# A causal mask moved from GpSimd's selects on the exponentials to TensorE's score accumulation

## The chip, the cores and the metric

The kernel runs on one core of one Trainium2 chip. The metric is device microseconds for one execution, as the median of several runs; before the change it is 1072.28 us (three runs, 1069.42 to 1074.27). A separate execution was profiled, and all rows shown here are from it. Engines are named as in the profile: PE is TensorE (PEld its weight loads), DVE is VectorE, ACT is ScalarE, POOL is GpSimd, SP is SyncE.

## The reference

Two transformer layers over 8 sequences of 512 tokens with 128 features, in float32. Each layer normalises, runs causal attention with 16 heads of 8 features, adds it, normalises again, runs a mixture of 8 experts and adds that. Layer 0 has 4 groups of keys and values and sends each token to one expert; layer 1 has a latent of 32 features, rotary positions and two experts a token. The part that the change touches is the mask of the softmax, the same in both layers:

```python
att = jnp.einsum('bsgmd,btgd->bgmst', q, k) / scale
causal = jnp.triu(jnp.ones((s, s), bool), 1)
att = jnp.where(causal, -jnp.inf, att)
att = jax.nn.softmax(att, axis=-1)
ctx = jnp.einsum('bgmst,btgd->bsgmd', att, v).reshape(b, s, DIM)
```

## The kernel before, in words

**Attention of one batch.** Queries and keys are split into three bf16 parts and stacked as rows, 48 for a head, so that one bf16 matmul gives scores as precise as float32; two heads (a pair) lie in the two halves of the partitions, rows 0 to 63 and 64 to 127. A batch is worked in four quads of four heads.

First come the maxima of every query row (`max`, L1258 to L1277 of TensorE's list): scores with queries on the partitions, to which masks are added in PSUM, then VectorE's maximum over them (L1557). The mask there is two matmuls of 64 columns a head: identity columns as weights (`ident_up`, L1274, and `ident_low`, L1276) and a 64 x 64 triangle of -3e38 as the moving side, once for each half of the 128 x 128 diagonal block. Four further rows of the stacks (`MASKROWS`) mask the quarter of the block that is wholly above the diagonal. The maxima are turned, split, parked in DRAM and loaded as three further rows of the query stack (`m_hi`, `m_mid`, `m_park`, `m_load`), so that a score comes out with its maximum subtracted.

Then the scores again, now with keys on the partitions (`score`, L1295). A quad has 8 blocks of keys by queries, packed in five units of two PSUM banks; a unit holds one or two blocks (`UNITS`, L52). ScalarE takes the exponential of a unit (L1503) into one of 10 slots of `scratch` (`EXPD`). GpSimd then zeroes what lies above the diagonal with `affine_select` (L1156), four selects a quad, each over four diagonal blocks of 128 x 128; `MASKS` says after which units. TensorE's `values` step (L1313, in two parts) multiplies the exponentials with the values, and a column of ones gives the sum; it waits on the count of selects (`masked`, L1304). ScalarE copies the result (L1399), TensorE turns it (`normalise`, L1323), VectorE divides (L1667). An exponential may only be written when the values of the quad two before have been read (L1501).

**Experts.** For each half of the batches the route is chosen on VectorE, then GpSimd scatters the rows to their expert's slots with indirect DMAs (L1167, 16 a burst in layer 0, 32 in layer 1), SP fetches slots and weights, and TensorE multiplies (L1381 and L1391). In layer 0 GpSimd gathers the results back (L1185); in layer 1 they are sent with scatters (L1175). Attention of the following batches runs among the experts.

**What sets the order.** A planner (`Timetable` and `Plan`) writes one list for each engine. Every step has a due time (from `FIRST_SCORES`, `LENGTHS`, `SCATTER` and the like, L74 to L94) and a cost on each engine (`PARTS`, L300). `make_orders` (L580) takes again and again the step that could start earliest by these costs, the due time deciding between equals; `needs` (L396) says what a step depends on. Each engine executes its list in order, so a step that waits holds everything listed behind it. GpSimd's list holds the selects, scatters, gathers, row statistics (L1120) and the last of the three splits (L1137, L1146); SP's list holds the DMAs.

GpSimd's part and the wait of the values are these:

```python
u = s.uses[0]
pool.wait_ge(read[u.bank], u.after)
units, stride, offs = MASKS[s.y]
first = 2 * SEQ * (s.slot - units + 1)
for off in offs:
    diag = scratch[:, first:first + 4 * stride].rearrange("p (x n) -> p x n", x=4)[:, :, off:off + P]
    pool.affine_select(out=diag, in_=diag, compare_op=ALU.is_ge, fill=0.0, base=0, pattern=[[0, 4], [1, P]],
                       channel_multiplier=-1).then_inc(masked, 1)
```

```python
pe.wait_ge(masked, MASKS_A_QUAD * (s.n // 2) + (MASKS_A_QUAD if s.y else 1))
```

Of the kernel before, what the change touches and what calls it, by code (L numbers as in the profile page):

```python
# [12 lines left out]
P = 128  # L13
# [42 lines left out]

MASKS = {1: (2, SEQ, (0,)), 3: (2, SEQ, (0, 384)), 4: (1, 256, (0,))}
MASKS_A_QUAD = 4

C_ID, C_FIRST, C_ONE, C_RANK, C_THR, C_SLOT, C_HALF = 0, 128, 256, 264, 272, 288, 328  # L60
C_TOKEN = 332
C_ALL = C_TOKEN + GT
M_UP, M_LOW, M_MASK, M_TRI, MASK_COLS = 0, 128, 256, 320, 448

# [12 lines left out]
FIRST_PREP = 8.0  # L77
FIRST_SCORES = 68.19
AHEAD = (92.93, 87.27)
LAG = 3.0  # L80
LENGTHS = (40.17, 37.6, 37.54, 35.9, 45.3, 45.3, 45.24, 41.35, 44.0, 44.0, 44.0, 45.86, 34.5, 37.66, 38.0, 37.51)
GAP = 0.29
HURRY = ((30.0, 30.0), (-4.49, 32.6))
SCATTER = ((1.8, 1.1), (2.08, 2.55))
EXPERTS_AFTER = ((6.0, 8.92), (12.95, 21.95))
SLOT = ((2.47, 2.51), (2.97, 1.57))
COMBINE = ((3.01, 2.0), (1.91, 0.67))
W1_COLS = (2 * FFN, FFN + FCH + DIM)
# [3 lines left out]
KEPT = 32  # L92
W1_AHEAD = 5.15
SEND_LAG = (70.0, 5.0)  # L94
# [162 lines left out]
def schedule():  # L257
# [50 lines left out]
    "m_park": (("sp", 0.5),), "m_load": (("sp", 1.0),),  # L308
    "score": (("pe", 0.27), ("act", 0.95), ("pool", 0.65)), "values": (("pe", 1.2), ("act", 0.52)),
    "normalise": (("pe", 0.5), ("dve", 0.5)), "turn_ctx": (("pe", 0.55), ("act", 0.52)), "project": (("pe", 1.1), ("dve", 0.62)),  # L310
# [24 lines left out]
class Plan:  # L335
# [18 lines left out]
    def parts(self, s):  # L354
        parts = (PARTS_L1 if s.layer else PARTS).get(s.kind) or PARTS[s.kind]
        if s.kind == "max":
            return PARTS_MAX[s.y[0]]
        if s.kind == "norm" and s.x == "lat":
            return (("act", 1.2), ("pool", 1.1))
        if s.kind == "values":  # L360
            return (("pe", 1.45), *parts[1:]) if s.y else (("pe", 0.95),)
        if s.kind == "score":
            return tuple((e, us * len(MASKS[s.y][2]) if e == "pool" else us) for e, us in parts if e != "pool" or s.y in MASKS)
        if s.kind == "second" and s.layer == 0 and s.x % OUT_GROUP != OUT_GROUP - 1 and s.x != SLOTS[s.layer] - 1:
            return parts[:2]
        if s.kind == "stacks" and s.layer == 0:
            return (("sp", 3.0),)
        return parts
# [27 lines left out]
    def needs(self, s, engine):  # L396
# [87 lines left out]
        if s.kind == "values":  # L484
# [3 lines left out]
            if y == 0:  # L488
                return ready + done("pool", of("score", layer, b, x, 1))
            return done("pool", of("score", layer, b, x, 3), of("score", layer, b, x, 4))  # L490
        if s.kind == "normalise":
# [207 lines left out]
def two_layers(nc, d):  # L699
    with ExitStack() as ctx:  # L700
# [3 lines left out]
        def sem(name):  # L704
            return ctx.enter_context(nc.semaphore(name))
# [11 lines left out]
        ident_up, ident_low = masks_bf[:, M_UP:M_UP + P], masks_bf[:, M_LOW:M_LOW + P]  # L717
        mask = masks_bf[:, M_MASK:M_MASK + P // 2]
        tri_bf = masks_bf[:, M_TRI:M_TRI + P]
# [92 lines left out]
        rs_made, stats_made = sem("rs_made"), sem("stats_made")  # L812
        lat_scaled, lo_made, summed, max_lo, masked = sem("lat_scaled"), sem("lo_made"), sem("summed"), sem("max_lo"), sem("masked")

# [295 lines left out]
        def _(pool):  # L1110
# [4 lines left out]
            for s in plan.order("pool"):  # L1115
# [31 lines left out]

                elif s.kind == "score":

                    u = s.uses[0]  # L1150
                    pool.wait_ge(read[u.bank], u.after)
                    units, stride, offs = MASKS[s.y]
                    first = 2 * SEQ * (s.slot - units + 1)
                    for off in offs:
                        diag = scratch[:, first:first + 4 * stride].rearrange("p (x n) -> p x n", x=4)[:, :, off:off + P]
                        pool.affine_select(out=diag, in_=diag, compare_op=ALU.is_ge, fill=0.0, base=0, pattern=[[0, 4], [1, P]],  # L1156
                                           channel_multiplier=-1).then_inc(masked, 1)

                elif s.kind == "scatter":
# [29 lines left out]
        def _(pe):  # L1189
# [7 lines left out]
            for s in plan.order("pe"):  # L1197
# [88 lines left out]
                elif s.kind == "score":  # L1286
# [4 lines left out]
                    for n, (x, j, off) in enumerate(UNITS[s.y]):  # L1291
                        pair = 2 * quad + x
                        for k in range(2):
                            rows = slice(64 * k, 64 * k + MAXROWS)
                            ins = pe.matmul(bank[u.bank + k][:, off:off + SEQ - j * P], k_stack[i][rows, k_of(layer, pair), j * P:(j + 1) * P],  # L1295
                                            q_stack[i][rows, pair, j * P:SEQ], start=True, stop=True)
                    ins.then_inc(full[u.bank], 1)

                elif s.kind == "values":
# [3 lines left out]

                    pe.wait_ge(masked, MASKS_A_QUAD * (s.n // 2) + (MASKS_A_QUAD if s.y else 1))  # L1304
                    if s.y == 0:
                        if quad == 0:
                            pe.wait_ge(*values_ready(layer, b))
                        room(u)
                    for j in ((0,), (1, 2, 3))[s.y]:
                        for c in range(4):  # L1310
# [501 lines left out]
def constants():  # L1812
# [7 lines left out]
    masks[:, M_LOW:M_LOW + P] = p[None, :] == half[:, None] + P // 2  # L1820
    masks[:, M_MASK:M_MASK + P // 2] = np.where(p[None, 0:P // 2] > half[:, None], NEG, 0.0)
    masks[:, M_TRI:M_TRI + P] = p[:, None] < p[None, :]
    c[:, C_FIRST:C_FIRST + P] = p[None, :] % GT != 0
# [53 lines left out]
```

## Time and profile before

| what | value |
|---|---|
| median of three runs | 1072.28 us |
| profiled execution | 1075.46 us |
| its span, first to last instruction | 1073.7 us |
| mean granted TensorE clock | 0.912 of full speed |
| busy: PE, DVE, ACT, POOL | 929.5, 688.3, 617.0, 480.1 us |
| instructions | 26677 |

The span is what the trace covers; the profiled execution's own time lies 1.8 us above it. Busy is the time in which an engine has an instruction under way; TensorE's matmuls are pipelined, so its busy time is not time at its peak. The granted clock has two levels, 1.2 and 2.4 GHz, and a figure between 0.5 and 1 is a mean over a stretch. The stages lie as follows: attention of layer 0 starts at some 62 us; the two expert stages of layer 0 run from about 268 to 363 and 518 to 615 us, those of layer 1 from about 849 us on. The last select is at 882 us, and what comes after the last attention is experts only.

### The profile page before, as it was taken

The numbers are of one execution on the slowest core, as the hardware profiler recorded it, in microseconds if no ns is written. First come the engines' busy times: TensorE is split into PE (matmuls) and PEld (weight loads), VectorE is DVE, ScalarE is ACT, GpSimd is POOL, SyncE is SP. The second block draws the span as 40 slices with busy tenths as digits, with TensorE's granted clock in tenths as the row PEclk, the third lists the DMA queues.
The fourth block names the chain that finished last, engine by engine and source line by source line (L and its number), as shares of the span: only waits on it lengthen the run. The fifth ranks groups of instructions, "written<-read, shape, count | busy, mean of one in ns | idle before, by whom it ended". The sixth has DMA issues, their size and how long they took to land.

```text
span 1073.7 us, 26677 instructions
## 1 busy us (share of the span) xinstructions
PE 929.5 (87%) x9732; PEld 619.4 (58%) x9732; DVE 688.3 (64%) x1480; ACT 617.0 (57%) x1148; POOL 480.1 (45%) x646
## 2 busy tenths in 40 slices
PE   4788898978999988996999988998888998889972
PEld 2444454534887644453778744554435568879971
DVE  2786878788545896979546689889866514211134
ACT  4157687662454576663454468766556875446640
POOL 3033433345111386337221187444785343766741
PEclk9768999996999998888999999888888999999995
DMA  6635323316676426227556313532441145777875
GB/s 147 158 84 159 99 67 80 89 53 196 197 203 189 123 72 173 66 59 207 175 177 174 87 35 93 126 93 63 157 99 52 25 119 141 203 215 231 247 238 148
DMA packets 142874, 142.86 MB, mean 133 GB/s; under 512 B 35036, under 2 KB 121116, under 8 KB 142588
## 3 DMA queue, kind: packets, MB, share of 16 engines
q1 hardware_dynamic: 136156, 127.61, 43.5%
q0 software_dynamic: 6592, 13.55, 3.9%
q8 instruction: 82, 1.34, 0.5%
q14 instruction: 44, 0.36, 0.1%
HBM read 100.31 MB, written 45.95 MB: 136 GB/s over the span
## 4 chain that ended last, share of the span: by engine, by line
PE 56%; DVE 13%; POOL 9%; issue 7%; ACT 6%; DMA 6%; SPq 1%; DVEq 0%; POOLq 0%; ACTq 0%
PE psum L1381 14%; PE psum L1313 11%; PE psum L1391 10%; DVE neg_max L1557 7%; POOL sorted_in L1167 5%; PE psum L1295 5%; PE psum L1271 4%; ACT scratch L1503 4%; POOL scratch L1156 2%; PE psum L1323 2%; PE psum L1241 2%; PE psum L1205 1%; POOL gathered L1185 1%; DMA gathered<-sorted_out,rows_of 1%; DMA scratch<-returned 1%
## 5 line engine op out<-in xcount | busy, mean ns | idle before, releaser
L1557 DVE TENSOR_REDUCE neg_max<-psum 128x2 f32<-128x768 f32 (+3 forms) x352 | 382.4, 1120 | 79.6 <-PE psum L1276 78.2
L1503 ACT ACTIVATE scratch<-psum 128x1024 f32<-128x1024 f32 x320 | 318.5, 1024 | 102.2 <-PE psum L1295 100.7
L1156 POOL TENSOR_SCALAR_AFFINE_SELECT scratch<-scratch 128x512 f32<-128x512 f32 x256 | 159.3, 640 | 324.2 <-ACT scratch L1503 323.6
L1313 PE MATMUL psum<-scratch,values 128*32 128x512 f32 (+3 forms) x2048 | 182.1, 482 | 14.1 <-POOL scratch L1156 11.9
L1381 PE MATMUL psum<-rows_t,w_now 128*128 128x128 f32 x1360 | 177.0, 281 | 9.4 <-DMA w_now<-in_w 6.5
L1271 PE MATMUL psum<-k_stack,q_stack 52*128 52x128 bf16 (+3 forms) x1024 | 150.3, 330 | 32.3 <-DVE neg_max L1557 20.9
L1381 PEld LDWEIGHTS psum<-rows_t,w_now 128*128 128x128 f32 x1360 | 163.5, 195 | 17.4 <-issue 8.5
L1295 PE MATMUL psum<-q_stack,k_stack 55*128 55x512 bf16 (+3 forms) x1024 | 128.3, 321 | 24.4 <-ACT scratch L1503 10.2
L1391 PE MATMUL psum<-w,hidden_t 128*128 x992 | 138.5, 284 | 7.1 <-DVE w L1554 5.7
L1391 PEld LDWEIGHTS psum<-w,hidden_t 128*128 128x128 f32 x992 | 123.1, 195 | 17.4 <-issue 17.0
L1539 ACT ACTIVATE hidden_t<-psum,w_now 128x128 f32<-128x128 f32 x312 | 88.9, 369 | 69.6 <-PE psum L1381 63.2
L1271 PEld LDWEIGHTS psum<-k_stack,q_stack 52*128 52x128 bf16 x1024 | 53.1, 98 | 98.5 <-issue 39.6
L1167 POOL DMA_INDIRECT sorted_in<-xn_half,rows_of x96 | 93.2, 971 | 33.9 <-issue 26.0
L1175 POOL DMA_INDIRECT returned<-w,goes_to x78 | 75.1, 963 | 72.0 <-DVE w L1554 52.6
L1313 PEld LDWEIGHTS psum<-scratch,values 128*32 128x32 f32 x2048 | 59.0, 117 | 83.6 <-issue 52.9
L1274 PE MATMUL psum<-masks_bf 64*128 64x64 bf16 x1024 | 98.5, 204 | 0.0
L1276 PE MATMUL psum<-masks_bf 64*128 64x64 bf16 x1024 | 96.0, 197 | 0.0
L1399 ACT ACTIVATE ctx_raw<-psum 128x512 f32<-128x512 f32 x64 | 38.2, 596 | 88.3 <-PE psum L1313 88.0
L1554 DVE TENSOR_TENSOR w<-psum,w_now 128x128 f32<-128x128 f32 x78 | 22.4, 293 | 102.1 <-PE psum L1391 95.5
L1295 PEld LDWEIGHTS psum<-q_stack,k_stack 55*128 55x128 bf16 x1024 | 36.8, 97 | 84.7 <-issue 39.6
L1276 PEld LDWEIGHTS psum<-masks_bf 64*128 64x128 bf16 x1024 | 56.9, 106 | 32.5 <-issue 10.0
L1274 PEld LDWEIGHTS psum<-masks_bf 64*128 64x128 bf16 x1024 | 54.5, 101 | 3.9 <-issue 0.5
(122 smaller groups left out, 1069.8 us busy)
## 6 DMA issues: line engine op xcount, KB each, us to landing
w_now<-in_w SPq DMA_DIRECT2D x78, 322.0 KB, 3.5
w_now<-in_w SPq DMA_DIRECT2D x46, 512.0 KB, 4.7
q_stack<-q_parts SPq DMA_DIRECT2D x64, 192.0 KB, 4.2
q_parts<-q_parts SPq DMA_DIRECT2D x16, 384.0 KB, 2.8
k_stack<-k_parts SPq DMA_DIRECT2D x32, 192.0 KB, 3.7
rows_in<-sorted_in SPq DMA_DIRECT2D x18, 258.0 KB, 3.9
sorted_in<-in_empty_rows SPq DMA_DIRECT2D x8, 516.0 KB, 5.5
q_parts<-q_parts SPq DMA_DIRECT2D x16, 256.0 KB, 3.1
```

What stands on the lines that cost most here:

```text
L1156: pool.affine_select(out=diag, in_=diag, compare_op=ALU.is_ge, fill=0.0, base=0, pattern=[[0, 4], [1, P]], channel_multiplier=-1).then_inc ...
L1167: pool.indirect_dma_start(sorted_in[s.layer][g][:, :], bass.IndirectOffsetOnAxis(ap=rows_of[g][k][:, t:t + 1], axis=0), xn_half[:, t, 0:wi ...
L1271: pe.matmul(out[:, j * width:end], q_stack[i][rows, pair, t * P:(t + 1) * P], k_stack[i][rows, k_of(layer, pair), 0:width], start=True, st ...
L1274: pe.matmul(out[:, end - P:end - P // 2], ident_up[half, :], mask[half, :], start=False, stop=False)
L1276: ins = pe.matmul(out[:, end - P // 2:end], ident_low[half, :], mask[half, :], start=False, stop=True)
L1295: ins = pe.matmul(bank[u.bank + k][:, off:off + SEQ - j * P], k_stack[i][rows, k_of(layer, pair), j * P:(j + 1) * P], q_stack[i][rows, pai ...
L1313: ins = pe.matmul(bank[u.bank][CW * c:CW * c + CW, j * P:SEQ], values[batch_of(s) % 3][:, j, col:col + CW], p[:, c % 2, off:off + SEQ - j ...
L1381: ins = pe.matmul(bank[v.bank][:, c * P:(c + 1) * P], w1_now[layer][w.slot][:, n * FFN + c * P:n * FFN + (c + 1) * P], rows)
L1391: ins = pe.matmul(bank[u.bank][:, 0:P], hidden_t[h.slot][:, k * P:(k + 1) * P], w2[layer][:, bass.ds(e, 1), k * DIM:(k + 1) * DIM].rearran ...
L1503: act.activation(expd[s.slot], psum[:, u.bank:u.bank + 2, :], ACT.Exp, scale=SCALE).then_inc(read[u.bank], 1)
L1539: ins = act.activation(hidden_t[s.slot][:, c * P:(c + 1) * P], bank[u.bank][:, c * P:(c + 1) * P], ACT.Relu, bias=w[:, FFN + c:FFN + c + 1])
L1557: return dve.tensor_reduce(out=out, in_=in_, axis=AX, op=op, negate=negate)
```

## The change

The selects are gone, and with them the semaphore `masked`, the tables `MASKS` and `MASKS_A_QUAD` and the POOL part of the `score` step. Each score block gets four more matmuls of 64 columns, two for each of the two heads: the weights are the identity columns that the maxima use, the moving side is a transposed triangle `mask_t`, and they accumulate in PSUM on the diagonal block (the first 128 columns of the score block). The constants gain 64 columns of masks. The values wait on the exponential of the last unit that they read. The planner's cost of a score on TensorE goes from 0.27 to 0.33 or 0.39, its POOL part is gone, and some of the due-time numbers differ.

```diff
-MASKS = {1: (2, SEQ, (0,)), 3: (2, SEQ, (0, 384)), 4: (1, 256, (0,))}
-MASKS_A_QUAD = 4
+VALUES = (((0,), 1), ((1, 2, 3), 4))
...
-M_UP, M_LOW, M_MASK, M_TRI, MASK_COLS = 0, 128, 256, 320, 448
+M_UP, M_LOW, M_MASK, M_MASK_T, M_TRI, MASK_COLS = 0, 128, 256, 320, 384, 512
...
-FIRST_SCORES = 68.19
+FIRST_SCORES = 63.2
 AHEAD = (92.93, 87.27)
 LAG = 3.0
-LENGTHS = (40.17, 37.6, 37.54, 35.9, 45.3, 45.3, 45.24, 41.35, 44.0, 44.0, 44.0, 45.86, 34.5, 37.66, 38.0, 37.51)
-GAP = 0.29
-HURRY = ((30.0, 30.0), (-4.49, 32.6))
-SCATTER = ((1.8, 1.1), (2.08, 2.55))
-EXPERTS_AFTER = ((6.0, 8.92), (12.95, 21.95))
+LENGTHS = (40.4, 37.9, 37.8, 37.72, 49.4, 49.4, 49.4, 45.5, 42.9, 42.9, 42.9, 44.8, 34.5, 37.66, 38.0, 37.51)
+GAP = -0.77
+HURRY = ((30.0, 30.0), (-4.49, 35.97))
+SCATTER = ((0.96, 1.1), (1.98, 2.55))
+EXPERTS_AFTER = ((8.59, 5.4), (12.95, 21.95))
 SLOT = ((2.47, 2.51), (2.97, 1.57))
-COMBINE = ((3.01, 2.0), (1.91, 0.67))
+COMBINE = ((2.94, 1.74), (2.69, 0.67))
...
-W1_AHEAD = 5.15
+W1_AHEAD = 4.57
...
-    "score": (("pe", 0.27), ("act", 0.95), ("pool", 0.65)), "values": (("pe", 1.2), ("act", 0.52)),
+    "score": (("pe", 0.27), ("act", 0.95)), "values": (("pe", 1.2), ("act", 0.52)),
...
-            return tuple((e, us * len(MASKS[s.y][2]) if e == "pool" else us) for e, us in parts if e != "pool" or s.y in MASKS)
+            return (("pe", 0.33 if s.y in (0, 1) else 0.39), parts[1])
...
-                return ready + done("pool", of("score", layer, b, x, 1))
-            return done("pool", of("score", layer, b, x, 3), of("score", layer, b, x, 4))
+                return ready + done("act", of("score", layer, b, x, 1))
+            return done("act", of("score", layer, b, x, 4))
...
-                elif s.kind == "score":
-
-                    u = s.uses[0]
-                    pool.wait_ge(read[u.bank], u.after)
-                    units, stride, offs = MASKS[s.y]
...
-                            ins = pe.matmul(bank[u.bank + k][:, off:off + SEQ - j * P], k_stack[i][rows, k_of(layer, pair), j * P:(j + 1) * P],
-                                            q_stack[i][rows, pair, j * P:SEQ], start=True, stop=True)
+                            pe.matmul(bank[u.bank + k][:, off:off + SEQ - j * P], k_stack[i][rows, k_of(layer, pair), j * P:(j + 1) * P],
+                                      q_stack[i][rows, pair, j * P:SEQ], start=True, stop=False)
+
+                        for lower, columns in enumerate((ident_up, ident_low)):
+                            first = off + lower * P // 2
+                            for k in range(2):
+                                half = slice(64 * k, 64 * k + 64)
+                                ins = pe.matmul(bank[u.bank + k][:, first:first + P // 2], columns[half, :], mask_t[half, :], start=False,
+                                                stop=bool(lower))
...
-                    pe.wait_ge(masked, MASKS_A_QUAD * (s.n // 2) + (MASKS_A_QUAD if s.y else 1))
+                    v = units[VALUES[s.y][1]].uses[0]
+                    pe.wait_ge(read[v.bank], v.after)
...
+    masks[:, M_MASK_T:M_MASK_T + P // 2] = np.where(p[None, 0:P // 2] < half[:, None], NEG, 0.0)
```

## Rows read from the trace of the kernel before

**Rows 1.** Windows: stretch, length, busy PE PEld DVE ACT POOL, clock, DMA share, GB/s.

```profile
62.00:225.00 163.00, 145.27 (x1888) 76.34 (x1892) 127.81 (x233) 122.17 (x188) 63.30 (x105) 0.94 0.37 96
...
268.00:372.00 104.00, 102.77 (x1029) 83.14 (x1029) 60.01 (x121) 53.11 (x79) 19.36 (x31) 1.00 0.60 175
...
518.00:615.00 97.00, 96.58 (x929) 79.67 (x928) 57.62 (x106) 45.15 (x66) 14.93 (x23) 1.00 0.55 162
```

**Rows 2.** The page's part on the chain that ended last, shares of the span.

```profile
PE 56%; DVE 13%; POOL 9%; issue 7%; ACT 6%; DMA 6%; SPq 1%; DVEq 0%; POOLq 0%; ACTq 0%
PE psum L1381 14%; PE psum L1313 11%; PE psum L1391 10%; DVE neg_max L1557 7%; POOL sorted_in L1167 5%; PE psum L1295 5%; PE psum L1271 4%; ACT scratch L1503 4%; POOL scratch L1156 2%; PE psum L1323 2%; PE psum L1241 2%; PE psum L1205 1%; POOL gathered L1185 1%; DMA gathered<-sorted_out,rows_of 1%; DMA scratch<-returned 1%
```

**Rows 3.** The page's costliest groups: the selects.

```profile
L1156 POOL TENSOR_SCALAR_AFFINE_SELECT scratch<-scratch 128x512 f32<-128x512 f32 x256 | 159.3, 640 | 324.2 <-ACT scratch L1503 323.6
```

**Rows 4.** The timeline around the first burst of scatters, engine by engine.

```profile
236.85 1.17 POOL L1167 DMA_INDIRECT sorted_in<-xn_half,rows_of  x1 [1.39 <-DVE rows_of L1765]
...
256.03 0.96 POOL L1167 DMA_INDIRECT sorted_in<-xn_half,rows_of  x1 [0.30 <-issue]
...
257.39 1.80 POOL L1156 TENSOR_SCALAR_AFFINE_SELECT scratch<-scratch 128x512 f32<-128x512 f32 x3
...
259.25 2.79 PE L1313 MATMUL psum<-scratch,values 128*32 128x384 f32 x24 [0.77 <-POOL scratch L1156]
...
262.11 0.60 ACT L1399 ACTIVATE ctx_raw<-psum 128x512 f32<-128x512 f32 x1 [17.73 <-PE psum L1313]
...
249.10 11.47 DVE L1557 TENSOR_REDUCE neg_max<-psum 128x2 f32<-128x1024 f32 x11 [0.37 <-PE psum L1276]
```

**Rows 5.** Windows of the three bursts, and of all attention (columns as in rows 1).

```profile
236.00:268.00 32.00, 24.80 (x280) 12.70 (x272) 27.05 (x37) 7.93 (x15) 19.30 (x22) 0.68 0.58 177
500.00:516.00 16.00, 9.49 (x117) 4.54 (x115) 10.55 (x22) 2.38 (x7) 12.11 (x15) 0.68 0.42 115
757.00:830.00 73.00, 60.70 (x680) 31.86 (x680) 52.41 (x90) 41.85 (x58) 52.27 (x65) 0.82 0.39 104
...
62.00:912.00 850.00, 765.35 (x8393) 476.44 (x8393) 611.75 (x1253) 525.88 (x861) 378.29 (x530) 0.92 0.42 117
```

**Rows 6.** Third burst: first scatter, chain at its end; windows of L1156, of L1167.

```profile
757.21 1.08 POOL L1167 DMA_INDIRECT sorted_in<-xn_half,rows_of  x1 [2.31 <-DVE rows_of L1765]
...
815.51 4.39 DMA sorted_in<-xn_half,rows_of
...
821.78 2.63 DMA q_stack<-max_parts_out
...
757.00:817.00 60.00, 12.48 (x21) 0.83 0.43 116
...
914.00:955.00 41.00, 30.72 (x32) 0.96 0.73 205
```

**Rows 7.** Pieces of the chain, 179 to 193 us: start, us, what, matmuls.

```profile
179.84 1.43 PE psum L1313 x24
...
181.61 0.22 PE psum L1295 x4
...
182.05 0.99 PE psum L1313 x8
...
191.91 0.06 PE psum L1271 x2
191.97 0.03 PE psum L1274 x2
...
192.38 1.00 PE psum L1313 x8
```

**Rows 8.** Who waited for whom: us in total, times, longest.

```profile
ACT scratch L1503 <- PE psum L1295: 100.7, 99, 8.8
...
PEld psum L1381 <- DMA w_now<-in_w: 6.7, 1, 6.7
```

**Rows 9.** A piece of the chain among the gathers, 642 us.

```profile
642.80 1.23 POOL scratch L1156 x2
```

More of the change, by code:

```diff
@@ L717, in two_layers @@
         ident_up, ident_low = masks_bf[:, M_UP:M_UP + P], masks_bf[:, M_LOW:M_LOW + P]
-        mask = masks_bf[:, M_MASK:M_MASK + P // 2]
+        mask, mask_t = (masks_bf[:, x:x + P // 2] for x in (M_MASK, M_MASK_T))
         tri_bf = masks_bf[:, M_TRI:M_TRI + P]
@@ L812, in two_layers @@
         rs_made, stats_made = sem("rs_made"), sem("stats_made")
-        lat_scaled, lo_made, summed, max_lo, masked = sem("lat_scaled"), sem("lo_made"), sem("summed"), sem("max_lo"), sem("masked")
+        lat_scaled, lo_made, summed, max_lo = sem("lat_scaled"), sem("lo_made"), sem("summed"), sem("max_lo")
         rows_set = sems("rows_set", STACKS)
@@ L1146, in _ @@
                     pool.tensor_tensor(max_parts[:, 2, :], max_rest[:, :], max_parts[:, 1, :], ALU.subtract).then_inc(max_lo, 1)
-                elif s.kind == "score":
-                    u = s.uses[0]
-                    pool.wait_ge(read[u.bank], u.after)
-                    units, stride, offs = MASKS[s.y]
[L1153 to L1157, printed above, removed]
                 elif s.kind == "scatter":
@@ L1308, in _ @@
                         room(u)
-                    for j in ((0,), (1, 2, 3))[s.y]:
+                    for j in VALUES[s.y][0]:
                         for c in range(4):
```

## The prediction

> **What bounds the kernel now.** I began with the windows by stage. In the attention stages no engine is full: from 62 to 225 us TensorE is busy 145 of 163 us, VectorE 128 and ScalarE 122, at a mean granted clock of 0.94. In the two expert stages of the first layer TensorE is full, 102.8 of 104 and 96.6 of 97 us [rows 1]. The chain of work that ended last, read next, is TensorE for 56% and GpSimd for 9%; the selects (L1156) hold 2% of it, some 20 us, the scatters (L1167) 5% [rows 2]. So GpSimd is busy little yet long on the chain, and the question is where. The costliest groups say what it waits for: 256 selects of 640 ns, with 324 us of idle time before them until ScalarE's exponentials are there [rows 3]. GpSimd executes in order, so whatever is listed behind a select waits too, and a select listed behind a burst of scatters waits for the burst.
>
> That happens in three stretches. In the first, 16 scatters run from 236.85 to 257.0 us, and three selects come after them at 257.39. TensorE's values of the waiting quad start at 259.25, behind the selects, and ScalarE's next piece is at 262.11 after 17.73 us without work, since the ring of exponentials is full until values are done [rows 4]. TensorE goes on with the maxima of the next batch, but from 236 to 268 us it is busy only 24.8 of 32, at a clock of 0.68; from 500 to 516, the second burst, 9.5 of 16, also at 0.68; from 757 to 830, the third, 60.7 of 73, at 0.82 [rows 5]. The third differs: its 32 scatters take from 757.2 us to the last one's start at 815.5, and among them 21 selects (the last as the window closes) take 12.5 us. Later 32 scatters with no select among them run within a window of 41 us [rows 6].
>
> **What the change costs.** A score block's masks become two pairs of 64-column matmuls, each pair in two row halves. Eight blocks a quad and 64 quads make 512 blocks, so 1,024 pairs (2,048 matmuls, as many as the maxima have at L1274 and L1276). Their price stands in the chain: four short heads of the maxima, each one pair of 128 columns (0.06) and two mask pairs, take from 191.91 to 192.38 us [rows 7]; (0.47 - 4 x 0.06) / 8 is 0.029 us a pair, weight loads included. So 1,024 x 0.029 = 30 us at the full clock. At the mean of 0.92 over 62 to 912 us [rows 5] it is 32 us.
>
> Here a rule speaks against the change. The rows show 24 matmuls in 0.47 us, or 20 ns each [rows 7]. The Trainium skill, page "TensorE: Matmul & The Clock Gate", section "Wait — 56ns, not 53.3ns?", says that starts of matmuls never come closer than about 25 ns, however few their columns. By that, 2,048 would cost an estimated 51 us instead of 30; the rows of matmuls paired in row halves do not agree with it.
>
> How much lies on the path? Values take 0.99 + 1.43 us a quad [rows 7], 155 us in all, and L1313 holds 11% of the chain, 118 us [rows 2]. Scores stream 512 columns in 0.22 us [rows 7]; at 2,560 columns a quad this is 70 us, and L1295 holds 5%, 54 us. So about three quarters of TensorE's attention work is on the path, and the mask pairs stand in the middle of it: 0.75 x 32 = 24 us. The three stretches are 121 of 850 us, 14%, and there TensorE has room, which leaves **20 us**. The ends are 17 (56%, TensorE's share of the chain, of 30) and 32 (all). The exponentials start later by 0.03 to 0.12 us a unit; ScalarE waits 99 times for scores already [rows 8], so this is the same cost seen from the other side, not a second one.
>
> **What it gives back.** The 256 selects go, and with them the waits. Values now wait for the last exponential itself. What is late next is this exponential, which needs its score; behind the wait on TensorE stand the next scores and maxima, as before.
> - First burst: its end does not move, as the first scatter waits for VectorE's places (the releaser in its row [rows 4]). Values and scores run during it instead of after it. TensorE's 7.2 idle us are then filled, and the experts that follow keep it full, so work done early is time saved: **7**. The ends are 2 (only the three selects, 1.80 us [rows 4]) and 12 (a part of what the half clock costs too).
> - Second burst: 6.5 us idle, so **6**, between 2 and 9.
> - Third burst: the scatters end up to 12.5 us earlier. The chain goes from the last one's landing to SP, whose fetch of rows waits for it, and on to the load of maxima listed behind that fetch, for which the next scores wait [rows 6]. TensorE has 12.3 us idle to pull work into: **10**, between 4 and 13.
> - The gathers that end an expert stage run on GpSimd among selects; a piece such as the 1.23 us at 642.80 is on the chain [rows 9]. I put a fifth of the 20 us of selects on the chain here, an estimate: **4**, between 0 and 6.
> - GpSimd's splits and row statistics no longer stand behind selects that wait: **2**, between 0 and 3; mostly TensorE and VectorE end last where they are used.
>
> The longer masks array (512 columns for 448) and its cast cost some tenths of a microsecond at the start; I take nothing.
>
> **The order.** The diff also changes the planner's costs and due times, so steps change places in every engine's list, fetches on SP's queue among them. No row prices that. The nearest is a late fetch: TensorE waits once 6.7 us for an expert's weights [rows 8]. One such wait more or less is the bound, 6.7 either way; I take 0, as nothing in the trace gives the sign.
>
> Sum: 20 - (7 + 6 + 10 + 4 + 2) = -9 us. The profiled execution took 1075.46 us, 1.8 more than its span, and is 3.2 us above the median of 1072.28. Taken from the median, this is **1063 us**.
>
> **Rivals.**
> 1. VectorE takes over. In the first burst VectorE is not idle: eleven maxima in a row run from 249.10 for 11.47 us [rows 4]. If maxima set the pace after the burst too, the values pulled ahead only leave TensorE idle later, and the first two bursts return 2 us each. Then 20 - (2 + 2 + 10 + 4 + 2) = 0: 1072. Against it: from 268 us on VectorE is busy 60 of 104 us, TensorE 102.8 [rows 1].
> 2. TensorE takes over, and the kernel gets slower. It is the fullest engine. In the attention stages every mask pair then stands ahead of an exponential that is waited for; all 32 us count, and only the 20 us of selects on the chain come back: +12, **1084**. For it: 145 of 163 us busy [rows 1]. Against it: TensorE's idle time in the bursts [rows 5]. It decides if the bursts and gathers return less than 27 us at this cost, counting 0.5% as slower.
> 3. The pairs do not run as pairs. Behind a score of up to 512 columns the two halves might not start together, and a pair costs twice: 60 us for 30, 40 on the path, against 29: +11, 1083. The price in the chain speaks against it [rows 7]. The floor that the Trainium skill states would act in the same direction.
> 4. The masks hide better and the bursts give all: 17 - (12 + 9 + 13 + 6 + 3) = -26, 1046. The low clocks speak for it [rows 5]: with work in hand the clock may not fall.
> 5. The order costs a wait of weights: 1070; or the change comes out near 1067 to 1075 in some other way.
>
> **How the numbers follow.** About 0.5%, 5.4 us, can be told from no change: faster is under 1066.9, slower over 1077.6. Forecast 0.42 (0.38 of it faster, 0.04 same), rival 1 0.18 (0.15 same, 0.03 slower), rival 2 0.14, rival 3 0.05, rival 4 0.16, rival 5 0.05 (0.01 faster, 0.02 same, 0.02 slower). That makes 0.55 faster, 0.21 same, 0.24 slower. The forecast's own range, from the ends of the returns, is 1055 to 1068. To hold 8 in 10 the range must take in rival 1, most of rival 4 and the lower half of rival 2: 1047 to 1081.
>
> **What would show it.** GpSimd's busy time falls by some 159 us to 320. Mask pairs in the score step cost 0.03 us in the chain; 0.06 at the full clock would prove rival 3. The third run of 32 scatters ends within 48 us of its first. ScalarE's gap of 17.7 us in the first burst is gone and the clock there is above 0.8; if the gap stays, with VectorE ahead of it, rival 1 is right. If L1295 and its masks grow by 25 us or more in the chain with the bursts filled, it is rival 2. The forecast is wrong if the bursts' windows show no less idle time on TensorE, or if selects were never what held the values there.

## The result and the profile after

| | before | after |
|---|---|---|
| median of the runs measured side by side, us | 1070.21 (16 runs) | 1059.57 (16 runs) |
| ratio to before, 95% interval | 1 | 0.9904 [0.9882, 0.9927] |
| profiled execution, us (its span) | 1075.46 (1073.7) | 1059.7 (1057.9) |
| mean granted clock of that execution | 0.912 | 0.951 |

The change is faster by 10.6 us, 8 to 13 by the interval. The forecast was 9 us. What follows shows that this is less agreement than it looks: the returns were smaller than forecast, the masks cost less on balance, and the two errors took each other away. That the number came out so near was in part luck.

The page's first part, one line of after: busy time of the engines. GpSimd is 155 us less busy than before (159.3 us of selects went [rows 3]).

```profile
PE 933.2 (88%) x11780; PEld 662.9 (63%) x11780; DVE 679.7 (64%) x1480; ACT 616.5 (58%) x1148; POOL 325.1 (31%) x390
```

The windows of the three bursts and of all attention in after, with the columns of [rows 5].

```profile
236.00:268.00 32.00, 24.58 (x288) 19.10 (x288) 21.56 (x38) 11.85 (x24) 13.19 (x17) 0.84 0.58 179
500.00:516.00 16.00, 13.74 (x85) 12.24 (x86) 6.79 (x10) 8.38 (x18) 4.29 (x7) 0.65 0.48 152
757.00:830.00 73.00, 64.50 (x1016) 37.31 (x1013) 53.31 (x91) 45.93 (x65) 29.97 (x34) 0.93 0.30 80
62.00:912.00 850.00, 778.83 (x10515) 530.23 (x10511) 606.57 (x1269) 530.48 (x878) 231.33 (x282) 0.96 0.42 120
```

The windows are fixed in time and the bursts have moved: the first scatter of the first burst starts at 228.57 us instead of 236.85. Read against [rows 5], TensorE is busy for 4.3 us more in the second window and 3.8 more in the third, but not in the first (24.58 for 24.80). The clock over all attention is 0.96 for 0.92.

The timeline of after around the first burst of scatters, by engine, which answers to [rows 4].

```profile
228.57 1.17 POOL L1156 DMA_INDIRECT sorted_in<-xn_half,rows_of  x1 [15.72 <-DVE rows_of L1762]
...
247.74 0.96 POOL L1156 DMA_INDIRECT sorted_in<-xn_half,rows_of  x1 [0.31 <-issue]
...
241.35 1.50 PE L1310 MATMUL psum<-scratch,values 128*32 128x384 f32 x24
...
242.92 0.60 ACT L1396 ACTIVATE ctx_raw<-psum 128x512 f32<-128x512 f32 x1 [2.45 <-PE psum L1310]
...
257.19 0.60 ACT L1396 ACTIVATE rows_t<-psum 128x512 f32<-128x512 f32 x1 [4.86 <-PE psum L1361]
...
244.92 3.48 DVE L1554 TENSOR_REDUCE neg_max<-psum 128x2 f32<-128x1024 f32 x3
```

The values that stood behind the burst now run inside it, at 241.35 us, and ScalarE's gap of 17.73 us is gone; the largest left is 4.86. The third burst, which answers to [rows 6], is read from the tile that the scatters write: number, shortest, median and longest in ns, first and last start.

```profile
L1156 POOL DMA_INDIRECT sorted_in<-xn_half,rows_of x32: 955/962/1437, 746.1 to 792.7; - x32
```

Its 32 scatters now start within 46.6 us, with splits and row statistics but no select between them, where they took 58.3. The price of the masks stands in the chain of after (start, us, what, matmuls), which answers to [rows 7]:

```profile
197.56 0.06 PE psum L1291 x4
...
197.68 0.06 PE psum L1291 x4
```

The two mask pairs of a score block, four matmuls, take 0.06 us at the full clock. That is 512 x 0.06 = 31 us in all, as forecast, and 15 ns for each matmul. The four start at 197.394, 197.397, 197.427 and 197.431 us: the two of a pair 3 or 4 ns apart, the pairs some 30 ns apart. The rule of the Trainium skill that the prediction weighed (page "TensorE: Matmul & The Clock Gate", section "Wait — 56ns, not 53.3ns?": starts no closer than about 25 ns) would make these four an estimated 0.10 us; for matmuls paired in row halves the measurement decides against it. Last, the waits of after (us in total, times, longest), which answer to [rows 8]:

```profile
ACT scratch L1500 <- PE psum L1291: 113.7, 109, 8.9
```

ScalarE waits for the masks where it waited for the scores: 13 us more in all, in 109 waits where there were 99.

### The profile page after: what moved, and what is told of

Its sections match the earlier page's. It is cut to its first block, busy times and chain, and to the rows that moved or that the text cites. A ratio compares the mean times of both kernels' runs of the same rounds, so it can differ in the third digit from the quotient of the medians.

```text
span 1057.9 us, 30512 instructions
## 1 busy us (share of the span) xinstructions
PE 933.2 (88%) x11780; PEld 662.9 (63%) x11780; DVE 679.7 (64%) x1480; ACT 616.5 (58%) x1148; POOL 325.1 (31%) x390
## 4 chain that ended last, share of the span: by engine, by line
PE 47%; issue 18%; POOL 11%; DVE 11%; DMA 5%; ACT 5%; SPq 1%; POOLq 0%; DVEq 0%; ACTq 0%
PE psum L1310 10%; PE psum L1378 8%; POOL sorted_in L1156 6%; PE psum L1388 6%; DVE neg_max L1554 6%; PE psum L1284 5%; PE psum L1260 4%; ACT scratch L1500 3%; PE psum L1320 2%; POOL gathered L1174 2%; PE psum L1291 2%; PE psum L1230 2%; POOL ln_small L1120 1%; DVE X L1581 1%; DMA q_stack<-max_parts_out 1%
## 5 line engine op out<-in xcount | busy, mean ns | idle before, releaser
L1378 PE MATMUL psum<-rows_t,w_now 128*128 128x128 f32 x1360 | 180.6, 285 | 6.5 <-DMA w_now<-in_w 5.8
L1378 PEld LDWEIGHTS psum<-rows_t,w_now 128*128 128x128 f32 x1360 | 167.2, 198 | 15.4 <-issue 7.6
L1310 PE MATMUL psum<-scratch,values 128*32 128x512 f32 (+3 forms) x2048 | 170.0, 457 | 2.7 <-ACT scratch L1500 1.4
L1260 PE MATMUL psum<-k_stack,q_stack 52*128 52x128 bf16 (+3 forms) x1024 | 144.8, 316 | 24.1 <-DVE neg_max L1554 11.9
L1284 PE MATMUL psum<-q_stack,k_stack 55*128 55x512 bf16 (+3 forms) x1024 | 139.1, 311 | 24.7 <-ACT scratch L1500 9.7
L1388 PE MATMUL psum<-w,hidden_t 128*128 x992 | 136.3, 282 | 4.7 <-DVE w L1551 1.9
L1156 POOL DMA_INDIRECT sorted_in<-xn_half,rows_of x96 | 93.3, 971 | 57.9 <-DVE rows_of L1762 30.3
L1291 PEld LDWEIGHTS psum<-masks_bf 64*128 64x128 bf16 x2048 | 90.7, 98 | 28.4 <-issue 5.2
L1291 PE MATMUL psum<-masks_bf 64*128 64x64 bf16 x2048 | 101.2, 193 | 0.0
L1284 PEld LDWEIGHTS psum<-q_stack,k_stack 55*128 55x128 bf16 x1024 | 50.5, 94 | 74.1 <-issue 30.2
L1263 PE MATMUL psum<-masks_bf 64*128 64x64 bf16 x1024 | 95.9, 199 | 0.0
L1265 PE MATMUL psum<-masks_bf 64*128 64x64 bf16 x1024 | 94.0, 194 | 0.0
L1146 POOL TENSOR_TENSOR max_parts<-max_rest,max_parts 32x128 bf16<-32x128 f32 x32 | 13.8, 430 | 251.2 <-ACT max_parts L1396 251.1
```

The source lines that it names most:

```text
L1156: pool.indirect_dma_start(sorted_in[s.layer][g][:, :], bass.IndirectOffsetOnAxis(ap=rows_of[g][k][:, t:t + 1], axis=0), xn_half[:, t, 0:wi ...
L1260: pe.matmul(out[:, j * width:end], q_stack[i][rows, pair, t * P:(t + 1) * P], k_stack[i][rows, k_of(layer, pair), 0:width], start=True, st ...
L1263: pe.matmul(out[:, end - P:end - P // 2], ident_up[half, :], mask[half, :], start=False, stop=False)
L1265: ins = pe.matmul(out[:, end - P // 2:end], ident_low[half, :], mask[half, :], start=False, stop=True)
L1291: ins = pe.matmul(bank[u.bank + k][:, first:first + P // 2], columns[half, :], mask_t[half, :], start=False, stop=bool(lower))
L1310: ins = pe.matmul(bank[u.bank][CW * c:CW * c + CW, j * P:SEQ], values[batch_of(s) % 3][:, j, col:col + CW], p[:, c % 2, off:off + SEQ - j ...
```

## The experiments

Eleven kernels were run; each was timed against the kernel before on the same chip. "Clock" is the mean granted clock over the kernel's runs. Microseconds in the last column are 1070 times the ratio's distance from 1.

| kernel | masks on TensorE | selects | lists | median, us | ratio [95%] | clock | us to before |
|---|---|---|---|---|---|---|---|
| before | none | 16 batches | before | 1070 | 1 | 0.919 | 0 |
| after | 16 batches | none | after | 1059.57 | 0.9904 [0.9882, 0.9927] | 0.940 | -10 |
| e1 | 16 | none | before | 1060.25 | 0.9914 [0.9881, 0.9948] | 0.940 | -9 |
| e2 | none | 16 | after's numbers | 1089.61 | 1.0177 [1.0126, 1.0228] | 0.905 | +19 |
| e3 | none | none | after | 1057.43 | 0.9891 [0.9841, 0.9942] | 0.919 | -12 |
| e4 | none | none | before | 1052.08 | 0.9844 [0.9795, 0.9893] | 0.923 | -17 |
| e5 | 16, each twice | none | after | 1076.08 | 1.0078 [1.0050, 1.0106] | 0.943 | +8 |
| e6 | batches 4, 8, 12, 13 | the other 12 | before | 1049.75 | 0.9824 [0.9786, 0.9863] | 0.939 | -19 |
| e7 | the other 12 | batches 4, 8, 12, 13 | before | 1069.49 | 1.0009 [0.9980, 1.0038] | 0.926 | +1 |
| e8 | 12, 13 | the other 14 | before | 1063.2 | 0.9896 [0.9855, 0.9937] | 0.927 | -11 |
| e9 | 8 | the other 15 | before | 1059.09 | 0.9878 [0.9839, 0.9916] | 0.927 | -13 |
| e10 | 4 | the other 15 | before | 1062.52 | 0.9899 [0.9860, 0.9938] | 0.927 | -11 |
| e11 | 8, 12, 13 | the other 13 | before | 1058.11 | 0.9855 [0.9813, 0.9897] | 0.933 | -16 |

**Masks moved, lists as before (e1).** The kernel before with the masks of after, no selects, and the values waiting for the exponentials; every due time and cost of the planner stays as before. Against after, two of the lines that go back:

```
-FIRST_SCORES = 63.2
+FIRST_SCORES = 68.19
...
-            return (("pe", 0.33 if s.y in (0, 1) else 0.39), parts[1])
+            return tuple((e, us * len(MASKS[s.y][2]) if e == "pool" else us) for e, us in parts if e != "pool" or s.y in MASKS)
```

> Masks on TensorE and no selects, but every engine's list is that of the kernel before (planner's costs and due times unchanged). Theory 1 (the prediction: masks cost 20 us on the path, the bursts and gathers return 29, the order is worth nothing): 9 to 11 us under the kernel before, near 1060. Theory 2 (the new order earns the gain): within 4 us of the kernel before, near 1070. Theory 3 (masks hidden, little returned): like theory 1 here.

0.9914 beside 0.9904: the new order of after, taken as a whole, is worth nothing that these runs can tell. Its lists are the old ones, so its trace shows the first burst without a change of order. First the windows of e1, then its timeline there.

```profile
236.00:268.00 32.00, 25.50 (x331) 15.64 (x324) 27.68 (x35) 9.44 (x19) 17.63 (x20) 0.79 0.63 191
500.00:516.00 16.00, 14.95 (x140) 11.58 (x137) 10.90 (x18) 7.22 (x16) 6.14 (x9) 0.89 0.62 192
757.00:830.00 73.00, 65.34 (x1044) 38.34 (x1043) 53.86 (x94) 47.71 (x68) 33.18 (x38) 0.94 0.33 93
```

```profile
244.92 13.49 DVE L1554 TENSOR_REDUCE neg_max<-psum 128x2 f32<-128x768 f32 x13 [0.79 <-PE psum L1265]
...
255.61 0.61 PE L1260 MATMUL psum<-k_stack,q_stack 52*128 52x512 bf16 x2 [0.26 <-DVE neg_max L1554]
...
256.25 2.79 PE L1310 MATMUL psum<-scratch,values 128*32 128x384 f32 x24
...
259.11 0.60 ACT L1396 ACTIVATE ctx_raw<-psum 128x512 f32<-128x512 f32 x1 [15.90 <-PE psum L1310]
```

No select is left, and still the values start only at 256.25 us (259.25 before) and ScalarE still stands for 15.90 us. In TensorE's list the values come after maxima, and each maximum waits for VectorE to read a bank: 13 reductions in a row, 13.49 us. In the profile of before the select was only the last of several releasers: the row of the values there ends in [0.77 <-POOL scratch L1156] [rows 4], so TensorE stood still for the select for 0.77 us only, and what came ahead of that was maxima. The second burst differs. In before TensorE stood still there for 3.18 us:

```profile
509.26 1.93 PE L1313 MATMUL psum<-scratch,values 128*32 128x512 f32 x8 [3.18 <-POOL scratch L1156]
```

In e1 the second and third windows did fill: 9.49 to 14.95 us, and 60.70 to 65.34.

**Due times alone (e2).** The kernel before with its selects, and the eight due-time numbers of after: FIRST_SCORES, LENGTHS, GAP, HURRY, SCATTER, EXPERTS_AFTER, COMBINE and W1_AHEAD.

```
-FIRST_SCORES = 68.19
+FIRST_SCORES = 63.2
...
-EXPERTS_AFTER = ((6.0, 8.92), (12.95, 21.95))
+EXPERTS_AFTER = ((8.59, 5.4), (12.95, 21.95))
...
```

> Selects stay on GpSimd, only the planner's due-time numbers of the changed kernel are put in. Theory 1 and 3: within 5 us of the kernel before, either way. Theory 2: most of the 10.6 us gain, 1060 to 1064.

19 us slower, well outside what was expected. The first scatter comes at 243.12 us instead of 236.85, and the values still stand behind a select:

```profile
243.12 1.17 POOL L1167 DMA_INDIRECT sorted_in<-xn_half,rows_of  x1 [0.33 <-DVE rows_of L1765]
...
265.51 2.79 PE L1313 MATMUL psum<-scratch,values 128*32 128x384 f32 x24 [2.10 <-POOL scratch L1156]
```

So these due times, put in by themselves, lose time; which of the eight numbers loses it was not tried. That after and e1 agree says that two orders are level with the masks on TensorE, not that order does not matter.

**No masks at all, in both orders (e3, e4).** These leave the causal mask of the diagonal blocks out. e3 is after without the mask matmuls; e4 is the kernel before without selects, its values waiting for the exponentials. First e3 against after, then e4 against before, where GpSimd's whole step with the selects goes:

```
-                                      q_stack[i][rows, pair, j * P:SEQ], start=True, stop=False)
...
-                        for lower, columns in enumerate((ident_up, ident_low)):
...
+                                      q_stack[i][rows, pair, j * P:SEQ], start=True, stop=True)
```

```
-                elif s.kind == "score":
...
-                    pe.wait_ge(masked, MASKS_A_QUAD * (s.n // 2) + (MASKS_A_QUAD if s.y else 1))
+                    v = units[(1, 4)[s.y]].uses[0]
+                    pe.wait_ge(read[v.bank], v.after)
```

> The changed kernel with the 2,048 mask matmuls of the scores left out and nothing in their place, so that the softmax sees keys above the diagonal inside the diagonal blocks; the lists are otherwise the same. It prices the masks on the path. Theory 1: 17 to 24 us under the changed kernel, near 1040. Theory 3: at most 6 us under it, 1054 or more. All of it on the path: 30 us under it.

> The kernel before without its selects and without any mask in their place (the diagonal blocks stay unmasked above the diagonal), values wait on the exponentials, every list otherwise unchanged. It prices what the selects held. Theory 1: 29 us under the kernel before, near 1041 (between 22 and 36). Theory 3: 10 to 14 us under it, near 1058. Theory 2: under 8 us.

e4 against before is everything that the selects held in the old lists: 16.7 us, between 11 and 22, where the prediction had 29. e1 against e4 is what the masks cost in the old order: 16.7 - 9.2 = 7.5 us. After against e3 is the same in the new order: 1.4 us. Either difference is uncertain by some 6 us, and both are far below 20.

**Each mask twice (e5).** If the first dose cost little because it lay in TensorE's idle time, a second should cost little too, as long as that lasts.

```
-NEG = -3.0e38
+NEG = -1.0e38
...
-                        for lower, columns in enumerate((ident_up, ident_low)):
...
+                        for lower, columns in enumerate((ident_up, ident_up, ident_low, ident_low)):
...
```

> The changed kernel with every mask matmul of the scores issued twice (4,096 instead of 2,048; the masking value is -1e38 for -3e38, so that twice of it stays finite). Theory A (the masks' cost is really 12 to 20 us on the path, and in the changed kernel most of it is paid back by a higher granted clock, 0.94 for 0.92): the second dose finds less clock to win and costs 10 to 20 us, 1070 to 1080, at a clock of at most 0.955. Theory B (mask matmuls fall into slack of TensorE): at most 5 us, 1060 to 1065, clock as in the changed kernel.

1.0078 - 0.9904 is 0.0174, or 19 us (16.5 by the medians). So 2,048 matmuls do cost what the forecast's path share gave, the second time. The chains' shares say the same of both doses. First e5's page, then e1's; the share of the mask line L1291 is 4% and 2%, rounded to whole per cent, so some 43 and 21 us.

```profile
PE psum L1378 12%; PE psum L1310 11%; PE psum L1388 8%; POOL sorted_in L1156 7%; PE psum L1284 6%; PE psum L1260 4%; DVE neg_max L1554 4%; PE psum L1291 4%; ACT scratch L1500 4%; PE psum L1230 2%; PE psum L1320 2%; PE psum L1194 1%; PE psum L1336 1%; PE psum L1361 1%; DMA scratch<-returned 1%
```

```profile
PE psum L1378 14%; PE psum L1310 12%; PE psum L1388 10%; DVE neg_max L1554 9%; PE psum L1284 6%; PE psum L1260 5%; ACT scratch L1500 4%; PE psum L1230 2%; PE psum L1320 2%; PE psum L1291 2%; PE psum L1194 2%; DVE X L1581 1%; PE psum L1336 1%; PE psum L1345 1%; DMA rows_in<-sorted_in 1%
```

The first dose stands on the chain with 21 us and yet costs 1 to 8. What differs is the clock column of the table: 0.919 to 0.940 from e3 to after, 0.923 to 0.940 from e4 to e1, but only 0.940 to 0.943 from after to e5. In each of these pairs the masks alone differ, and in the first two the clocks of the single runs do not overlap (e3 at most 0.924 and after at least 0.929; e4 at most 0.928 and e1 at least 0.932).

The windows show what that does. Each runs between two starts of one event, ScalarE's copy of a batch's last values (ctx_raw, fourth quad). First from batch 1 to batch 3, in e3, after and e5; then from batch 5 to batch 7, in e3 and after.

```profile
133.84:201.40 67.56, 63.45 (x882) 34.44 (x882) 56.57 (x91) 53.85 (x84) 7.28 (x12) 1.00 0.31 78
133.24:203.04 69.80, 66.48 (x1122) 40.35 (x1122) 56.77 (x91) 54.20 (x84) 7.29 (x12) 1.00 0.29 76
133.29:205.59 72.30, 69.69 (x1363) 43.73 (x1363) 57.10 (x91) 54.55 (x84) 7.28 (x12) 1.00 0.27 71
```

```profile
349.69:446.82 97.13, 87.81 (x944) 46.37 (x942) 80.47 (x191) 68.66 (x117) 40.83 (x52) 0.89 0.38 109
353.25:442.82 89.57, 82.12 (x1200) 48.40 (x1198) 79.99 (x191) 67.89 (x117) 41.19 (x51) 1.00 0.41 118
```

Where the clock is 1.00 in all three, the first dose costs 2.24 us for two batches and the second 2.50. From batch 14 to 15, at 1.00 as well, they cost 1.24 and 1.25 for one batch (43.75, 44.99 and 46.24 us), and in the old lists, e4 to e1, the same two stretches grow by 2.30 and 1.02. At 1.0 to 1.25 us a batch, all sixteen make an estimate of 16 to 20 us, for either dose. So at the same clock the masks cost about what was forecast. From batch 5 to 7 after has more to do than e3 and is 7.56 us shorter, at a clock of 1.00 for 0.89: stretches like this one pay most of the first dose back. It is not so everywhere. From batch 11 to 14 the clock falls from 0.92 in e3 to 0.88 in after, and the stretch grows by 7.17 us. These are single executions. By what step the added matmuls lead to a higher mean clock is not shown, and no kernel here changed the clock alone.

**Where the return lies (e6, e7).** The old lists, with masks on TensorE only in the four batches whose values stand in or behind the three bursts (e6), or only in the other twelve (e7). For e6:

```
+ON_PE = (4, 8, 12, 13)
...
-                elif s.kind == "score":
+                elif s.kind == "score" and not on_pe(s):
...
+                        if on_pe(s):
+                            for lower, columns in enumerate((ident_up, ident_low)):
...
+                    if on_pe(s):
+                        v = units[(1, 4)[s.y]].uses[0]
+                        pe.wait_ge(read[v.bank], v.after)
+                    else:
+                        pe.wait_ge(masked, selects_before(s) + MASKS_A_QUAD * quad + (MASKS_A_QUAD if s.y else 1))
```

> Lists of the kernel before; batches 4, 8, 12 and 13 of the 16 (those in attention while scatters run) have their masks on TensorE, the other twelve keep GpSimd's selects. If the returns lie in the bursts alone: 8 to 13 us under the kernel before, 1058 to 1063. If selects elsewhere hold a share in proportion: 2 to 4 us under it.

> The complement: lists of the kernel before, twelve batches with masks on TensorE, selects for batches 4, 8, 12 and 13 only. If the returns lie in the bursts alone: no faster than the kernel before, 1070 to 1077. If selects elsewhere matter: 1062 to 1067.

e6 is the fastest version here, 1049.75 us, 19 us under before and 9 under after, and its interval does not touch that of after. It is better than what was expected if the returns lie in the bursts alone. e7 gains nothing, as expected in that case. So the whole return of the change lies in four batches of sixteen. In the other twelve the selects cost nothing that shows: e6, which keeps them, is not behind e4, which has none, and from batch 1 to 3 before takes 68.54 us and e4 68.55. The masks that take their place do cost: e6 to e1 is 10 us for three quarters of the masks (9.6 by the ratios, 10.5 by the medians). Beside the selects of the bursts, in e7, the same masks cost only 1 us net, between -2 and 4. From batch 1 to 3 e7 takes 70.87 us, 2.33 more than before, but from batch 5 to 7 it takes 101.27 us at a clock of 0.95 where before takes 104.38 at 0.90. The waits show that the selects of e6 still wait for long, and the windows that its bursts are filled all the same.

```profile
POOL scratch L1166 <- ACT scratch L1525: 265.3, 82, 16.1
```

```profile
236.00:268.00 32.00, 26.43 (x314) 17.66 (x315) 27.40 (x34) 9.85 (x19) 15.79 (x18) 0.79 0.69 207
500.00:516.00 16.00, 14.89 (x128) 13.67 (x128) 10.47 (x19) 7.15 (x16) 2.65 (x5) 1.00 0.67 198
757.00:830.00 73.00, 62.54 (x851) 34.70 (x854) 53.24 (x91) 51.94 (x76) 40.67 (x55) 0.95 0.27 77
```

265 us of waiting cost nothing there: it is idle time of an engine that is not late. The timeline of e6 in the first burst shows again what holds the values in the old lists once no select stands before them:

```profile
242.51 13.50 DVE L1579 TENSOR_REDUCE neg_max<-psum 128x2 f32<-128x768 f32 x13 [0.37 <-PE psum L1286]
...
256.70 0.60 ACT L1421 ACTIVATE ctx_raw<-psum 128x512 f32<-128x512 f32 x1 [15.54 <-PE psum L1335]
```

ScalarE stands for 15.54 us and goes on as soon as VectorE's 13 reductions are through.

**One burst at a time (e8 to e11).** The same kernel with fewer batches in the list; below that of e8. In e9 it holds 8, in e10 4, in e11 8, 12 and 13.

```
-ON_PE = (4, 8, 12, 13)
+ON_PE = (12, 13)
```

> The kernel before with the mask on TensorE in batches 12 and 13 of 16 alone (the third burst of scatters); the other 14 batches keep GpSimd's selects and every list is the one of before. Theory A (each burst returns about what the kernel without selects or masks shows behind it, less a microsecond or two of masks): that kernel's lead over the one before grows by 11 us over this burst, so 1058 to 1062 us, ratio 0.989 to 0.993 to before. Rival B (the bursts are not additive: what an earlier one gives back is partly taken again by a later one, so the last one holds most of the 19 us of the four batches together): 1050 to 1056, ratio 0.982 to 0.987. Rival C (the gain of the four batches is not the bursts'): 1067 or more, ratio above 0.996.

> The kernel before with the mask on TensorE in batch 8 of 16 alone (the second burst); the other 15 keep the selects, every list is the one of before. Theory A (additive, as the lead of the kernel without selects grows by 6 to 8 us over this burst): 1061 to 1065, ratio 0.992 to 0.996. Rival B (a later burst takes it again): 1067 to 1071, ratio 0.997 to 1.001.

> The kernel before with the mask on TensorE in batch 4 of 16 alone (the first burst); the other 15 keep the selects, every list is the one of before. Theory A (there the select was only the last releaser: in TensorE's list the values stand behind maxima that VectorE paces, which end 3 us earlier at most): 1066 to 1070, ratio 0.996 to 1.000. Rival B (the whole 7 us that the prediction gave this burst): 1061 to 1064, ratio 0.992 to 0.995.

> The kernel before with the mask on TensorE in batches 8, 12 and 13 of 16 (second and third burst); the other 13 keep the selects, every list is the one of before. Theory A (additive, first burst worth 2 to 3 us): 1051 to 1055, ratio 0.983 to 0.987, 2 us behind the kernel that has batch 4 on TensorE as well. Rival B (the first burst worth its full 7 us): 1056 to 1060, ratio 0.988 to 0.992.

Each burst alone returns 8 to 13 us (by medians 7.6, 11.8 and 8.3; by ratios 11, 13 and 11). The second and third together return 16, with the first 19. e8 and e11 came out where the additive theory had them by their ratios; by their medians they lie 1 and 3 us above. e9 gained more than it allowed for. e10 went against it: the first burst alone gained at least 6.6 us by its interval. And the theory itself falls, as 35 us of single returns by the ratios, or 28 by the medians, are not 19. To see where the time comes from inside a run, the same event, the start of ScalarE's copy of a batch's last values, was followed through the timelines. This is us earlier (-) or later (+) than in the profile of before:

```
batch (before, us)   after    e1     e4     e6     e8     e9    e10    e11
 3 (204.7)            -1.6   +0.7   -0.9   -1.6   -2.1   -1.1   -1.7   -1.2
 4 (262.1)           -19.2   -3.0   -2.8   -5.4   -2.4   -1.3   -6.1   -1.4
 5 (351.4)            +1.9   -1.6   -3.4   -5.9   -2.4   -1.3   -6.3   -1.3
 7 (455.8)           -12.9   -3.1   -3.9   -6.6   -2.5   -2.3   -9.3   -1.8
 8 (514.5)           -26.2  -10.4  -12.1  -14.5   -2.6   -9.9  -13.6   -9.7
 9 (613.7)            -9.9   -8.6  -12.2  -14.5   -2.6   -9.5  -13.7   -9.1
11 (709.1)           -13.0   -5.6  -12.4  -14.7   -3.1   -8.4  -11.2   -8.3
14 (843.0)           -14.7  -13.8  -24.3  -22.9   -6.9  -10.7  -10.5  -11.9
15 (884.3)           -11.0  -12.7  -24.2  -22.9   -6.8  -10.6  -10.4  -11.9
```

These are single executions, and that of before lies 5 us above its median, so a column's level is uncertain by several us; its steps say more. The first burst is the step from batch 3 to 4: 2 to 4 us in the old lists, 4.4 in e10. In after it is 17.6, and all of it is given back by batch 5, where the experts stand between. The second burst, from 7 to 8, is 8 us wherever batch 8 was changed on the old lists (7.3 to 8.2), and in e10, where it was not, 4.3. The third, from 11 to 14, is 12 in e4, 8 in e1 and e6, 4 in e8 and e11, and 2 in e9, where these batches are as before. e10's steps outside its own burst are as large as the one in it: 3 us between batches 5 and 7, and back 2.5 between 9 and 11. Its excess over 4 us therefore comes from stretches in which its instructions are those of before, and these steps go with the granted clock of the profiled execution: from batch 6 to 7 it takes 54.42 us at 0.91 where before takes 57.16 at 0.85, from batch 9 to 10 51.28 at 0.80 for 45.85 at 0.96. The mean clock of e8, e9 and e10 is 0.927, that of before 0.916 in the runs beside them. In the profiles half of that difference or more lies ahead of batch 0's last values (0.96, 0.97 and 0.96 for 0.83), where it is worth 1 to 2 us. What raises it, and why three single bursts gain more than the four batches together, was not settled.

## Why the prediction was right in sum and wrong in its terms

- **The bound.** GpSimd in order, selects behind bursts: right for the second and third burst, not for the first. e6 against e7 puts all of the return in the batches of the bursts. GpSimd's busy time of 325 us and the third burst of 46.6 us are as foreseen. GpSimd's share of the chain decides nothing: 9% in before [rows 2], 11% in after, 7% in e4, 2% in e1 and 10% in e6.
- **The price of a mask pair** was right (0.03 us, [rows 7] and the chain above), and so was its path share: 20 us forecast, 16 to 20 from the stretches at the same clock, 21 on e1's chain, 16.5 to 19 for a second dose. **The 20 us in the sum were wrong** all the same: the sum held the clock of before, 0.92. With masks it was 0.94, and the net cost was 1.4 us in the new order and 7.5 in the old. Rival 4 had named this ("with work in hand the clock may not fall") and tied it to higher returns; the clock came, the returns did not.
- **The returns of 29 us were 16.7** (11 to 22); e6, with a quarter of the masks in it, has 19 (15 to 23). By steps in the timelines of e4: the first burst 2 us for 7, the second 8 for 6, the third 12 for 10, the gathers (batch 5 to 7, and 9 to 11) 0.5 and 0.2 for 4 together. Those steps add to 23 us, more than the medians give, for the reason above.
- **The first burst's step failed as argued.** "Values and scores run during it instead of after it" does not follow from taking the select away: rival 1's mechanism, maxima paced by VectorE, holds the values there in the old lists. The prediction read the values as waiting behind the selects, and their row gives that wait 0.77 us [rows 4]. The sign that was to decide it (ScalarE's gap gone) misled in after, where new lists put the values first and hid the mechanism. That gain of 17.6 us was lost again before the next batch. What the first burst is worth stays open between 2 us (e4's step) and 7 or more (e10's interval).
- **The order at 0** was right for the pair that matters (after and e1), and its bound of 6.7 us was too narrow for the due times alone: +19 with selects. Without masks the new order is 5 us behind (e3 and e4), which their intervals do not tell from nothing.
- **Rival 2's sign was no sign.** In e1 the scores and their masks hold 6% and 2% of the chain, 85 us for 54, more than the 25 us that were to prove it, and the kernel is 9 us faster. A share of the chain grows also when another engine leaves it.
- **The forecast's own range**, 1055 to 1068, is said to come from the ends of the returns. These are 8 and 43 us in sum, which at a cost of 20 us gives 1049 to 1084, so the narrow range does not follow from them. The measured 1059.57 lies in both.

## What to carry to other kernels

Before moving a small step off an engine that works in order, find the places where it stands behind something long, and move it there only: here 4 batches of 16 hold the whole gain, and moving the other 12 as well costs 10 us. A releaser in a wait row is the last one, not the only one; look in the waiting engine's own list for what stands just ahead, as that is what is late next. Price added TensorE work with a second dose as well as by its removal, and compare stretches at the same granted clock: here the first dose cost 1 to 8 us net and the second 17 to 19, while at a clock of 1.00 either cost 1.0 to 1.25 us a batch.

## What the runs showed of the hardware that was not expected

More matmuls went with a higher granted clock on the same lists: 0.919 without masks, 0.940 with 2,048 of them and 0.943 with 4,096, over 6 to 18 runs each. A quarter of the masks, in the batches of the bursts, already went with 0.939 (e6), while three quarters elsewhere went with 0.926 (e7). Stretches with the same matmuls also differ: ahead of batch 0's last values (685 matmuls) the profile of before has 0.83 and those of e8, e9 and e10 have 0.96 or 0.97. Adding the masks alone raised the mean clock; by which step from TensorE's work to the granted clock, no run here shows.
